# Weights as the standing operand in gate and up, a loop written out, and routing steps moved to other engines and units

### What is the reference?

```python
xn = _layernorm(x)
x = x + attn(xn) + ffn(xn)
# ffn: r2 = xn + rotary_attention(rmsnorm(xn, ln1_w)) @ wo
xn2 = rmsnorm(r2, ln2_w)
probs = softmax(xn2 @ gate_w.T)
_, sel = top_k(probs + bias_e, 4)
rw = probs[sel] / max(sum(probs[sel]), 1e-12)
hmid = silu(xn2 @ weg[e]) * (xn2 @ weu[e]) * cw[:, e]   # per expert e
return r2 + sum_e(hmid @ wed[e]) + (silu(xn2 @ wsg) * (xn2 @ wsu)) @ wsd
```

### What was edited?

Gate and up take the weights as the standing operand and the rows as the moving one, so that the hidden block comes out turned and H goes; the factor 0.5 of H moves to the slot weights and to the shared expert's addition. The loop is written out. Squares and row scaling of the second normalisation are spread on ACT over units 31 to 35 (`scale_rows` below is ACT's), its weight is applied where the turned rows leave PSUM, the merges of the two residuals go to POOL, the rank bank is copied to SBUF at once, and the row scatters go out over five units (4, 7, 7, 7, 7) where they went out over three (9, 8, 15).

```diff
     DENSE, MOE = HALF + 9, HALF + 13
-    SQUARES, ROWS, TURN, LOGITS = HALF + 2, HALF + 3, HALF + 4, HALF + 5
-    RANKS, SCATTER = HALF + 7, HALF + 9
+    TURN, LOGITS, RANKS = HALF + 3, HALF + 4, HALF + 6
+    SQUARED = {HALF - 1: (0, 1), HALF: (2, 3), HALF + 1: (4, 5), HALF + 2: (6, 7)}
+    FINAL = {0: HALF - 4, 2: HALF - 3, 4: HALF, 6: HALF + 1}
+    SCALED = {(HALF + 1, 1): (0, 1), (HALF + 2, 1): (2, 3), (HALF + 3, 0): (4, 5), (HALF + 3, 1): (6, 7)}
+    MERGED = {HALF + 2: 4, HALF + 3: 6, HALF + 5: 0, HALF + 6: 2}
+    SENT = {HALF + 8: (0, 0, 4), HALF + 9: (2, 2, 3), HALF + 10: (2, 2, 3), HALF + 11: (2, 2, 3), HALF + 12: (3, 3, 1)}
...
-        if n == TURN and slot in (1, 2, 3, 4):
-            found.append(("T2", slot - 1))
-        if n == LOGITS and slot == 1:
+        if n in (TURN, TURN + 1) and slot in (1, 2):
+            found.append(("T2", 2 * (n - TURN) + slot - 1))
+        if n == LOGITS and slot == 4:
...
-            if slot == 6 + i:
+            if slot == 5 + i:
                 found.append(("Y", r))
-        if rs and slot == 5:
-            found.append(("H", rs[0]))
...
-            for n in range(-2, START):
-                step(n, None)
-            with eng.Fori(0, GA - 1) as it:
-                for n in range(START, START + GS):
-                    step(n, it)
-            for n in range(START + (GA - 1) * GS, UNITS):
+            for n in range(-2, UNITS):
                 step(n, None)
...
+            def merge(t):
+                kept(pool, ("O", FINAL[t]))
+                kept(pool, ("O", HALF + 4 if t == 0 else HALF + 5 if t == 2 else HALF + 1))
+                pool.tensor_tensor(accB[:, t:t + 2, :], accB[:, t:t + 2, :], accA[:, t:t + 2, :],
+                                   ALU.add).then_inc(merged, 1)
...
                     if landed:
                         scatter_y(landed[0], 1)
+                    send_rows(n, 0)
                     normalise(n, it, range(2))
                     if landed:
                         scatter_y(landed[1], 0)
+                    send_rows(n, 1)
                     normalise(n, it, range(2, TB))
...
-                if SCATTER <= n < SCATTER + 3:
-                    for i in range((0, 9, 17)[n - SCATTER], (9, 17, NT * TOPK)[n - SCATTER]):
-                        scatter_rows(i)
+                send_rows(n, 2)
...
-                    for j in range(2):
-                        for k in range(KD):
-                            tok = (2 * r + j) * P
-                            lhs = x2T[:, k, tok:tok + P] if r < SHARED else xbT[:, r % 2, k, j * P:(j + 1) * P]
-                            rhs = sgu[:, k, :] if r < SHARED else wgu[(r - SHARED) % 3][:, j, k, :]
-                            m = pe.matmul(dst[:, j * 2 * P:(j + 1) * 2 * P], lhs, rhs, start=j == 0 and k == 0,
-                                          stop=j == 1 and k == KD - 1, skip_group_check=True)
-                elif kind == "H":
...
+                    if r < SHARED:
+                        for w in range(2):
+                            for k in range(KD):
+                                m = pe.matmul(dst[:, w * 2 * P:(w + 1) * 2 * P], sgu[:, k, w * P:(w + 1) * P],
+                                              x2T[:, k, 2 * r * P:(2 * r + 2) * P], start=w == 0 and k == 0,
+                                              stop=w == 1 and k == KD - 1, skip_group_check=True)
+                    else:
+                        for w in range(2):
+                            for j in range(2):
+                                for k in range(KD):
+                                    m = pe.matmul(dst[:, (2 * w + j) * P:(2 * w + j + 1) * P],
+                                                  wgu[(r - SHARED) % 3][:, j, k, w * P:(w + 1) * P],
+                                                  xbT[:, r % 2, k, j * P:(j + 1) * P], start=w == 0 and j == 0 and k == 0,
+                                                  stop=w == 1 and j == 1 and k == KD - 1, skip_group_check=True)
...
+            def scale_rows(tiles):
+                for t in tiles:
+                    act.wait_ge(ln_pow, 2 * B + t // TB + 1)
+                    act.wait_ge(rp_lo["Qrope"], HALF)
+                    act.activation(x2r[:, t, 0:D], accA[:, t, :], ACT.Identity,
+                                   scale=rstd[:, 2, t:t + 1]).then_inc(rows_scaled, 1)
...
-                elif kind == "H":
+                elif kind == "R":
                     ve.wait_ge(j_mm, CHUNK[ch] + 1)
...
+                    ve.tensor_copy(xb_t[:, 0:2 * NT * E], src[:, :]).then_inc(taken[BANK[ch]], 1)
```

### Where does the old version spend its time?

How to read it: one execution, slowest core, us unless ns; L and a number is a source line. 1 busy time by engine, 2 the same in 40 slices (tenths; PEclk the granted TensorE clock), 3 DMA queues, 4 the chain that set the end, 5 groups by cost and what they waited for, 6 DMA issues and landing times.

```text
span 827.7 us, 15040 instructions
## 1 busy us (share of the span) xinstructions
PE 754.8 (91%) x4431; PEld 666.4 (81%) x4431; DVE 572.8 (69%) x1729; ACT 477.1 (58%) x1178; POOL 480.1 (58%) x559
## 2 busy tenths in 40 slices
PE   1899998999899999988969875999999999999995
PEld 1678887888888888977858764888888888889884
DVE  5877878797787877768778753656666666666575
ACT  3776776677677765555434431465555655555551
POOL 3679676676767684234232578356555765655453
PEclk9999999999999999999999998899999999999998
DMA  5000000000101199201000333257796777667543
GB/s 162 26 15 27 14 27 14 19 19 13 40 25 29 35 316 260 64 10 38 18 26 1 110 104 105 85 141 164 182 226 136 191 173 167 135 157 170 117 83 101
DMA packets 103632, 77.54 MB, mean 94 GB/s; under 512 B 6966, under 2 KB 102410, under 8 KB 103562
## 3 DMA queue, kind: packets, MB, share of 16 engines
q1 hardware_dynamic: 92378, 63.32, 27.0%
q0 software_dynamic: 10752, 12.74, 9.3%
q10 hardware_dynamic: 432, 0.67, 0.3%
HBM read 51.88 MB, written 24.82 MB: 93 GB/s over the span
## 4 chain that ended last, share of the span: by engine, by line
PE 62%; DVE 17%; issue 9%; ACT 7%; POOL 2%; DMA 1%; another core or an unknown queue 1%; DVEq 0%; SPq 0%; POOLq 0%; ACTq 0%
PE j L811 15%; PE ob L811 10%; PE s L811 8%; PE zb L811 7%; PE t L943 6%; ACT probs L1092 4%; PE ob L893 3%; PE j L893 3%; DVE probsT L1348 2%; DVE probs L1333 2%; PE j L905 2%; PE zb L905 2%; POOL probs L680 1%; PE s L928 1%; DMA acc_b<-in_L_attn_x_dram 1%
## 5 line engine op out<-in xcount | busy, mean ns | idle before, releaser
L680 POOL TENSOR_SCALAR probs<-probs,inv_sum 128x128 f32<-128x128 f32 (+3 forms) x256 | 148.6, 592 | 194.1 <-DVE inv_sum L1339 190.0
L1092 ACT ACTIVATE probs<-probs,neg_max 128x128 f32<-128x128 f32 (+3 forms) x256 | 143.0, 559 | 141.6 <-DVE neg_max L1333 119.4
L811 PE MATMUL s<-k_heads,q_heads 128*128 128x256 f32 (+2 forms) x576 | 142.6, 369 | 6.7 <-DVE neg_max L1333 6.2
L1333 DVE CUSTOM_DVE_ANT_0 probs<-s,mask 128x128 f32<-128x128 f32 (+3 forms) x256 | 120.4, 485 | 22.9 <-PE s L811 9.2
L702 POOL DMA_INDIRECT moe_sum_dram<-late,slot_tokens x64 | 101.4, 1584 | 47.4 <-ACT late L1166 34.4
L1348 DVE TENSOR_TENSOR probsT<-t,probsT 128x384 fp32r<-128x384 f32 (+2 forms) x192 | 101.4, 548 | 13.0 <-ACT probsT L1099 11.5
L1099 ACT ACTIVATE probsT<-t 128x384 fp32r<-128x384 f32 (+2 forms) x192 | 90.0, 487 | 31.0 <-PE t L943 26.4
L811 PEld LDWEIGHTS s<-k_heads,q_heads 128*128 128x128 f32 x576 | 94.1, 193 | 15.3 <-DVE neg_max L1333 11.0
L943 PE MATMUL t<-ident,probs 128*128 128x128 f32 x640 | 96.1, 278 | 9.9 <-POOL probs L680 6.6
L943 PEld LDWEIGHTS t<-ident,probs 128*128 128x128 f32 x640 | 76.6, 143 | 19.7 <-issue 8.0
L811 PE MATMUL zb<-probsT,v_heads 128*128 128x512 f32 (+2 forms) x324 | 67.9, 355 | 6.1 <-DVEq L1720 4.7
(11 more groups left out here) (246 smaller groups left out, 1565.6 us busy)
## 6 DMA issues: line engine op xcount, KB each, us to landing
x_slots_dram<-mask SPq DMA_DIRECT2D x1, 8480.0 KB, 41.6
late<-x_slots_dram SPq DMA_DIRECT2D x32, 265.0 KB
late<-in_L_ffn_weg_dram SPq DMA_DIRECT2D x64, 128.0 KB
late<-in_L_ffn_weu_dram SPq DMA_DIRECT2D x64, 128.0 KB
late<-in_L_ffn_wed_dram SPq DMA_DIRECT2D x64, 128.0 KB
moe_sum_dram<-mask SPq DMA_DIRECT2D x2, 1152.0 KB, 6.9
raw_qk<-in_L_ffn_wq_dram SPq DMA_DIRECT2D x16, 128.0 KB, 2.2
raw_o<-in_L_ffn_wo_dram SPq DMA_DIRECT2D x8, 256.0 KB
```

What stands on the lines that cost most here:

```text
L680: pool.tensor_scalar(piece, piece, rinv[:, u % 2, i:i + 1], 1.0, ALU.mult, ALU.mult).then_inc(p_norm, 1)
L811: m = pe.matmul(dst, lhs(a), rhs(b), start=first and i == 0, stop=last_ and i == 2, skip_group_check=skip)
L1092: act.activation(piece, piece, ACT.Exp, bias=nmax[:, u % 2, i:i + 1], scale=-1.0, accum_out=rsum[:, u % 2, i:i + 1]).then_inc(e_done, 1)
L1333: ve.tensor_tensor_reduce(pr[:, u % 2, P_OFF[i]:P_OFF[i] + width], bS[i % 2][:, 0:width], mask_t[:, S - width:S], INV_SCALE, BIG, ALU.add, ...
```

### What were the times without the change?

| | |
|---|---|
| time, median of 3 | 825.27 us (822.76 to 826.56) |
| profiled execution, time and span | 829.81 and 827.7 us |
| busy: PE, DVE, ACT, POOL | 754.8, 572.8, 477.1, 480.1 us |
| weight loads (PEld), beside PE | 666.4 us |
| chain that ended last | PE 62%, DVE 17%, issue 9%, ACT 7%, POOL 2% |
| PE busy, 560 to 690 us | 130.00 of 130 us |

### What happened to the run time?

Run time went down by 2.7%.

The changed kernel took 801.82 us (median of four, 799.69 to 804.28) beside 824.01 us before: a ratio of 0.9728, 95% interval 0.9681 to 0.9775, 22 us less. The profiled execution took 799.75 us, its span is 797.9 us.

What follows compares the result with a forecast made beforehand. The prediction took TensorE to bound the expert units, and POOL's row burst and the rank bank to starve it from 410 to 560 us. Its sum, 8 + 15 - 4 + 5, about 25 us less, gave 799 us, range 785 to 814.

Steps and rivals of the forecast that it cites:

- the loop: Units 3 to 26: TensorE idles 3 of each 75 us; without its jumps, 5 us gained over three rounds.
- the turn of the hidden block: Expert and dense units: removing it saves 0.44 us in 16 expert units, less in four dense units, about 8 us.
- the routing: From 410 to 560 us: seven rows a unit, merges on POOL and early bank copy return 12 to 16 us; 15 summed.
- a late last row: Before the first expert unit: last row leaves late, a new slot-row wait of some 5 us; the sum took off 4.
- a pass costs by its columns: Gate and up: twice the multiplications at half the columns should still take 1.73 us per pair, weight loads hidden.
- The rival of the prediction: Narrow gate and up weight loads unhidden, 26 us, and late last scatter stalls first expert unit: 832 us; slower 0.04.
- waits of 13.4 us on the hidden block: Between 410 and 560 us: TensorE waits, one of 10.6 us, blamed on POOL sending fifteen rows in one unit.
- The wait that was called new: At the first expert unit: TensorE waits some 5 us for the slot rows because the last row leaves later.
- the 4.7 us wait for the bank that VectorE holds: Between 410 and 560 us: TensorE waits 4.7 us on the rank bank; copying it out at once was to help.

### Why the sum came out and its terms did not

The forecast was 799 us (785 to 814), the result 801.82 us, 22 us less than before. **The largest part is the moved routing with the rows that it sends, 9 to 11 us, then the loop, 8 to 9 us, then the turn of the hidden block, 4 to 5 us.** The last two were each put back alone (8.6 and 4.6 us). The first is what these leave of the 22 us, 9.0, and 11.2 by the traces: 5.7 in units 35 to 40, 5.5 in units 41 to 45. It was not put back as a whole.

The terms of the forecast were 8 us for the turn, 15 for the routing less 4 for a late last row, and 5 for the loop: 24 us, though 799 is 26 below the 825.27 that it started from. The turn gave 3.4 us less than its term and the loop 3.6 us more. That these cancel is luck.

**The turn of the hidden block: right mechanism, size off.** The prediction took 0.44 us off each of 16 expert units and a little off four others, 8 us, on the step that "a pass costs by its columns", so that gate and up would not grow. An expert unit became 16.45 us long where it was 16.75: 0.30 us. With the turn and the standing rows put back alone the kernel took 806.46 us, 4.6 us more. The step that failed is the pace of narrow products: eight 128-column products of a pair (sixteen passes) take 1.78 us, four 256-column ones (eight passes) 1.73. With the wide products put in (the second block multiplied by the first block's weights) a unit took 16.33 us, so two pairs lose 0.12 us to narrowness. By the pair that is 0.05 us over eight more passes, 6 ns a pass. The Trainium skill, "TensorE: Matmul & The Clock Gate", section "Wait — 56ns, not 53.3ns?", gives a fixed cost of about 2.5 ns for each multiplication at the full clock; the direction agrees with this trace, the size is over twice that for a pass here, and the measurement decides. No run shows how many of the page's multiplications one fp32 pass stands for. The rival of the prediction (0.1 us on each narrow product, 26 us) did not happen.

**The rows: right in its net size, wrong in its reason.** The prediction read waits of 13.4 us on the hidden block as POOL sending fifteen rows in one burst, expected 12 to 16 us from sending seven a unit, with the residuals merged on POOL and the rank bank (the PSUM bank of the experts' ranks) copied out at once, and called for 5 us off for a late last row, of which its sum took 4. The net, 9 to 11 us, is near the 11 forecast. But with the old rhythm of 9, 8 and 15 rows put back in the changed kernel it took 801.17 us: the spread by itself is worth nothing.

What counts is when the last row leaves, and that is set by when the first one leaves and by what POOL does in between. A row costs POOL 0.96 us and 0.30 us to the next, so 32 rows are 40 us, and its other work stands between them. Before, POOL waited 4.1 us for VectorE's last step of the routing and sent the first row 17.8 us after unit 40's copy of z; after the change, with the routing a unit earlier, the first row left 4.1 us after it. Most of that is given back, since from the first row to the last POOL now takes 56.3 us where it took 45.6: two more weight splits and eight more scalings lie between. Counted in us from unit 40's copy of z, one trace each:

| | first row | last row | units 41 to 45 take |
|---|---|---|---|
| before (second trace) | 17.8 | 63.3 | 86.5 |
| after | 4.1 | 60.5 | 81.1 |
| after, old rhythm of rows | 13.2 | 58.7 | 83.1 |
| after, old rhythm one unit later | 26.9 | 76.0 | 97.0 |
| after, rows sent earlier | 4.1 | 51.8 | 76.2 |
| after, rows without a pause, scaling on ACT | 4.1 | 45.6 | 68.6 |

In all six, unit 45 ends 20.6 to 24.5 us after the last row leaves. After the change the chain reads (start, length):

```profile
490.79 1.27 POOL w_qk L666
...
492.22 2.79 DMA x_slots_dram<-late,dest
...
495.02 2.73 DMA late<-x_slots_dram
...
497.89 1.09 PE j L891 x4
```

The last row goes out behind a weight split, lands in 2.79 us, the slot rows are loaded in 2.73 us, and only then TensorE turns the first expert rows. Before, in the second trace, the last row was followed by another split and by the scalings that TensorE needed:

```profile
508.07 0.96 POOL x_slots_dram L691
...
509.06 1.06 POOL w_kv L666
...
510.20 2.34 POOL w_kv L670
512.54 2.05 POOL probs L680 x4
...
514.63 1.97 PE t L943 x8
```

Three runs bear this out. With the old rhythm one unit later (first row at 458.6 us, not 445.2) the kernel took 816.2 us, 15 us more than with that rhythm in its old place. With 6, 8, 8 and 10 rows in units 40 to 43, none in unit 44 and POOL's other work as it was, it took 796.04 us, 5.8 us less than the changed kernel. With all rows sent without a pause, the scalings moved to ACT and the last weight splits behind the rows, it took 790.12 us. The same scaling on ACT without moving the rows took 803.29 us: what had to change was the order of POOL's work, not only its amount.

**The wait that was called new** was foreseen at 5 us and measured at 5.2 us. The unit that holds it did not grow by it: unit 45 took 28.16 us before, in the second trace, with a wait of 10.7 us for scaled probabilities, and 26.87 us after the change.

**The rank bank.** The prediction counted the 4.7 us wait for the bank that VectorE holds as part of the gain. That wait is gone, and waits of 3.5 us for the new heads and 2.1 us for the rank products stand in its place: units 38 and 39 together took 31.6 us before and 31.8 after. The gain of that stretch is in units 35 and 37, 3.2 and 3.5 us, the units in which VectorE scaled the rows and, after its merges, began the routing; that part was not tried alone, so its cause is not shown.

**The loop: right side, size too small.** Forecast 5 us; with the loop put back alone the kernel took 810.46 us, 8.6 us more, and written out alone in the kernel before it saved 8.4 us (816.48 beside 824.87). The prediction counted TensorE's idle time and left out what follows it. At a jump VectorE stood still for 2.4 us with its operand ready, TensorE waited 2.06 us for it, and the next six passes took 2.57 us in place of 1.49, with a granted clock of 0.52 for 2.6 us. In the first trace of the kernel before both units at a jump took 3.5 us longer in this way; in the second trace one of them did, and the other took 2.0 us longer, its six passes 1.49 us at a granted clock of 1.00. With the loop on VectorE alone the units of the loop took 7.3 us more, with it on all the other engines 0.9 us more. The Trainium skill, "Runtime: NRT & Kernel Launch", section "Instruction fetch mechanics", says that a taken branch whose target is outside the engine's instruction window has to fetch the code first; VectorE's stall at the jump agrees with that. In the four traces in which VectorE loops, each of its eight stalls at a jump holds one packet of a DMA queue that the profile lists as "instruction": it starts 0.3 to 0.5 us after VectorE's last operation and takes 0.3 to 0.5 us. The records do not show whose code it brought, nor what fills the rest of the stall.

**A row that misled.** The 10.6 us wait on the hidden block came from an execution in which ACT and VectorE waited for something that the profile does not name, 3 to 6 us at a time. In a second trace of the same kernel these waits are absent and a wait of 10.7 us stands at the scaled probabilities, behind the fifteen rows and a weight split on POOL. So POOL's burst did hold TensorE, but not through the hidden block. The wait is as long in both, which is luck too, and why the sum survived a wrong reading.

### What carries over to other kernels?

Where one engine has a fixed amount of serial work (here 32 scatters of 1.27 us with their gaps) between two stages, its first start and whatever is queued between its pieces set when it ends and so the time; cutting the burst into smaller ones moves the wait without shortening it. Put work that is not needed yet behind the last piece, and check that the program order lets the freed engine run ahead. Before a wait is given a cause, trace the kernel a second time if the traced execution is slower than the timed ones.

### What did the runs show of the hardware?

A short stall can cost TensorE more than its length. At one of VectorE's jumps TensorE idled 2.1 us and then ran 2.6 us at a granted clock of 0.52 (the lower of its two levels, 1.2 of 2.4 GHz, for nearly all of it; window of the kernel before):

```profile
140.80:143.40 2.60, 2.58 (x7) 2.29 (x8) 2.12 (x9) 1.83 (x6) 0.25 (x1) 0.52 0.16 56
```

It need not: in a second trace of that kernel TensorE idled 2.0 us at the same jump and ran on at 1.00. In the stretch that holds the wait for the slot rows the clock was 0.50, right behind it 0.54, then 1.00 (windows of the kernel after):

```profile
491.00:497.90 6.90, 1.67 (x9) 1.40 (x7) 2.00 (x7) 1.44 (x4) 2.13 (x2) 0.50 0.32 95
497.90:501.30 3.40, 3.40 (x11) 2.83 (x12) 0.66 (x4) 1.32 (x4) 0.00 (x0) 0.54 0.85 240
501.30:506.00 4.70, 4.70 (x40) 4.66 (x39) 2.32 (x7) 2.64 (x7) 0.82 (x2) 1.00 0.40 118
```

In the 3.4 us behind that stall the four turns took 1.09 us, which take 0.44 us in a later unit. A jump of a hardware loop cost VectorE 2.3 to 2.6 us in the four traces in which VectorE loops. When only the other three engines looped, the units at a jump took 8.48 us in place of 8.33.
